# Attention and a routed feed-forward in one kernel: the order of work where one stage passes into the other, and when combine weights are sent

**Trace summary.** One profiled execution on the slowest core, in us unless ns is written; L12 is line 12 of the kernel. 1 busy time (PEld: TensorE's weight loads), 2 busy tenths in 40 slices (PEclk: granted clock), 3 DMA queues, 4 the chain that ended last, 5 costly groups with the idle time before them and its releaser, 6 DMA issues.

```text
span 248.8 us, 6409 instructions
## 1 busy us (share of the span) xinstructions
PE 221.1 (89%) x2411; PEld 144.5 (58%) x2413; DVE 171.3 (69%) x416; ACT 146.5 (59%) x228; POOL 115.4 (46%) x185
## 2 busy tenths in 40 slices
PE   8668899999999999998987699899989999939993
PEld 3335566666666767665654467676656666615661
DVE  6989799989899898988994467255999232221331
ACT  3235899888799797887878774764221332521231
POOL 2775067576567656662221000172684366324450
PEclk9999999999999999999999589997999999995998
DMA  7970000000000000000000000495900394077101
GB/s 207 286 202 4 3 3 7 3 3 3 4 3 3 3 3 1 4 4 3 3 3 0 3 0 3 114 226 129 218 0 0 100 228 101 5 180 157 45 0 42
DMA packets 17097, 14.32 MB, mean 58 GB/s; under 512 B 5017, under 2 KB 12780, under 8 KB 17068
## 3 DMA queue, kind: packets, MB, share of 16 engines
q1 hardware_dynamic: 16774, 13.48, 23.1%
q10 hardware_dynamic: 294, 0.44, 0.5%
HBM read 12.73 MB, written 1.18 MB: 56 GB/s over the span
## 4 chain that ended last, share of the span: by engine, by line
PE 58%; DVE 23%; issue 8%; ACT 6%; DMA 1%; POOL 1%; DVEq 0%; ACTq 0%; POOLq 0%
DVE negmax L619 11%; PE bank_st L1385 7%; PE bank_av L1385 6%; PE bank_av L1220 4%; PE bank_t L1362 4%; PE bank_s L1152 3%; PE bank_t L1165 3%; PE bank_t L1364 3%; PE bank_t L1363 3%; PE bank_s L1362 3%; PE bank_s L1364 3%; PE bank_s L1363 3%; PE bank_t L1193 2%; PE bank_st L1152 2%; DVE q2T L612 2%
## 5 line engine op out<-in xcount | busy, mean ns | idle before, releaser
L619 DVE TENSOR_REDUCE negmax<-bank_s 128x6 f32<-128x768 f32 x64 | 60.8, 950 | 5.9 <-PE bank_s L1181 5.3
L543 POOL TENSOR_TENSOR hid<-u,cb 128x512 f32<-128x512 f32 x32 | 40.9, 1293 | 43.7 <-DVE u L937 18.4
L1011 ACT ACTIVATE prob<-bank_st 128x768 f32<-128x768 f32 x64 | 52.1, 815 | 10.9 <-PE bank_st L1209 10.3
L1005 ACT COPY qkT<-bank_t 128x1024 bf16<-128x1024 bf16 x32 | 32.3, 1008 | 6.9 <-PE bank_t L1165 6.9
L937 DVE SCALAR_TENSOR_TENSOR u<-bank_t,bcol,s 128x512 f32<-128x512 f32 x18 | 13.5, 749 | 27.2 <-ACT s L1095 25.6
L1095 ACT ACTIVATE s<-bank_s,bcol 128x512 f32<-128x512 f32 x18 | 12.4, 688 | 28.3 <-PE bank_s L1364 28.3
L937 DVE SCALAR_TENSOR_TENSOR u<-bank_s,bcol,s 128x512 f32<-128x512 f32 x18 | 13.4, 747 | 21.9 <-ACT s L1095 12.9
L1095 ACT ACTIVATE s<-bank_t,bcol 128x512 f32<-128x512 f32 x18 | 12.4, 686 | 24.9 <-PE bank_t L1364 24.9
L1152 PE MATMUL bank_s<-maskb 64*128 64x128 bf16 x256 | 18.4, 219 | 9.5 <-DVE negmax L619 7.2
L462 POOL TENSOR_SCALAR qcat<-negmax 128x8 bf16<-128x8 f32 x28 | 6.5, 233 | 37.6 <-DVE negmax L626 37.6
L1152 PEld LDWEIGHTS bank_s<-maskb 64*128 64x128 bf16 x256 | 8.3, 94 | 23.7 <-issue 21.3
(11 more groups left out here) (177 smaller groups left out, 538.2 us busy)
## 6 DMA issues: line engine op xcount, KB each, us to landing
cb<-combine_scratch SPq DMA_DIRECT2D x32, 256.0 KB, 5.7
w<-We_in SPq DMA_DIRECT2D x3, 512.0 KB, 3.9
y_out<-w SPq DMA_DIRECT2D x4, 256.0 KB, 2.8
xs<-x_in SPq DMA_DIRECT2D x1, 896.0 KB, 6.5
cs<-ctx_in SPq DMA_DIRECT2D x1, 896.0 KB, 9.1
maskf<-masks_in ACTq DMA_DIRECT2D x1, 320.0 KB, 4.0
w<-ws_in SPq DMA_DIRECT2D x3, 64.0 KB, 3.9
xs<-x_in SPq DMA_DIRECT2D x1, 128.0 KB, 3.0
```

Of the source, the lines that this page charges most:

```text
L543: g.tensor_tensor(hid[:, r % H_BUFS, :], u[:, c % U_BUFS, :], cb[:, part % CB_BUFS, r % CB_STEP, :], ALU.mult).then_inc(hid_done, 1)
L619: v.tensor_reduce(negmax[:, j % 2, 2 * a:2 * a + 2, :], bank_s[:, :, 0:3 * P].rearrange("p h (n s) -> p h n s", s=P), AX_X, ALU.max, negat ...
L1005: s.copy(qkT[:, j, :, :], ps_t).then_inc(qk_ready, 1)
L1011: s.activation(prob[:, j % 2, 2 * a:2 * a + 2, :], bank_st[:, :, 0:3 * P], ACT.Exp).then_inc(exp_done, 1)
```

**Old kernel.**

- Time, median of 3: 252.22 us
- Profiled execution: 250.65 us, span 248.8 us
- PE busy: 221.1 us (89%)
- DVE / ACT / POOL busy: 171.3 / 146.5 / 115.4 us
- Mean granted TensorE clock: 0.963
- Chain that ended last: PE 58%, DVE 23%, issue 8%, ACT 6%
- Granted clock, 165 to 170 and 170 to 175 us: 0.87 and 0.78

**Reference program.**

```python
# x, ctx: 8 x 256 x 128 float32
x = x + tanh(g_xattn) * attention(layernorm(x), ctx, ctx)      # 16 heads of 8, ALiBi bias, causal mask as -inf
x = x + tanh(g_ffn) * ffn(layernorm(x))

def ffn(x):                                   # 2048 tokens, 16 experts of 128 -> 64 -> 128
    p = softmax(x @ gate_w.T)                 # selection on p + gate_b
    keep the 2 of 4 groups of experts with the largest sum of their two best
    idx = the 2 best experts in them; combine[t, idx] = p[t, idx]
    h = silu(x @ We1 + be1) * (x @ We3 + be3)             # of every expert
    y = sum over experts of combine * (h @ We2 + be2)
    z = (silu(x @ ws1 + bs1) * (x @ ws3 + bs3)) @ ws2 + bs2   # shared, width 128
    return y + z
```

**Patch.** The end of attention is put in another order on all engines: the four last exponents stand ahead of the first SiLU, the choice of experts for the first half of the tokens stands on VectorE ahead of the first gated product, and the normalising and transposing of batch 5 moves to steps 5 to 7, into another bank, so that the last copy of second queries no longer waits for it. The hidden products of chunk 0 are split in two. The combine weights of the four groups are transposed at t = 3, 4, 16, 17 (6, 8, 20, 27 before), outputs are finished at 14, 20, 29 (17, 22, 30), the down products catch up by t = 14, and the choice for the second half of the tokens starts at t = 12 (14). On the SyncE queue the weights of groups 1 and 2 stand ahead of the first output, those of group 3 ahead of the second. Inside attention, the merge of statistics in the third unit goes behind the copy of second queries, and the masks of the transposed scores go ahead of the wait for it.

```diff
--- before.py
+++ after.py
@@ -80,9 +80,9 @@
 CB_BUFS = 6
 LAG = 2
 DRAIN = 4
-WEIGHTS_AT = (6, 8, 20, 27)
-OUT_AT = (17, 22, 30)
-DOWNS = (0,) * 4 + (1,) * 9 + (2, 4, 5, 7, 9, 11, 13, 15, 17, 19, 21)
+WEIGHTS_AT = (3, 4, 16, 17)
+OUT_AT = (14, 20, 29)
+DOWNS = (0,) * 4 + (1,) * 5 + (2, 4, 6, 8, 10, 12)
 NB1 = 2 * CH + 1
 
 
@@ -342,6 +342,10 @@
 
             return b + (j - steps) // per, (j - steps) % per
 
+        def xt_target(group):
+
+            return ps_xt if group < EARLY - 1 else ps_xt_last[:, 0:SEQ] if group < EARLY else ps_xt_last
+
         def exists(b):
 
             return not isinstance(b, int) or 0 <= b < B
@@ -397,9 +401,11 @@
                                      source.to_broadcast([INTER, CB_STEP, TG])).then_inc(cb_in[n % CB_BUFS], 16)
 
             send_weights(0)
-            for g in range(NG):
-                if g + 1 < NG:
-                    send_weights(g + 1)
+            send_weights(1)
+            send_weights(2)
+            send_out(0)
+            send_weights(3)
+            for g in range(1, NG):
                 send_out(g)
             sp.wait_ge(out_sent, 16 * NG)
 
@@ -606,8 +612,6 @@
                     wait(dve, xt_done, b - 2)
                 if j == 1:
                     wait(dve, logit_done, min(b - 2, EARLY_LOGITS))
-                if n == UNITS - 1:
-                    dve.wait_ge(xt_done, EARLY)
                 wait(dve, st_done, 2 * n - 2)
                 v.tensor_copy(q2T[:, j % 2, :, :], ps_t2).then_inc(q2_ready, 1)
 
@@ -669,7 +673,7 @@
                 first, last_b = STAT_GROUPS[group]
                 dve.wait_ge(xth_ready, group + 1)
                 at = slice(SEQ * first, SEQ * last_b)
-                v.tensor_tensor(xTl[:, at], ps_xt_last if group == EARLY else ps_xt, xTh[:, at].bitcast(F32),
+                v.tensor_tensor(xTl[:, at], xt_target(group), xTh[:, at].bitcast(F32),
                                 ALU.subtract).then_inc(xtl_ready, 1)
 
 
@@ -854,8 +858,6 @@
                     if j == 2 and exists(b + 2):
                         tile_stats(b + 2, 0)
                         tile_stats(b + 2, 1)
-                        merge_stats(b + 2)
-                        variance(b + 2)
                     if b == B - 1 and j == 0:
                         softmax_end(0)
                     if b == B - 1 and j == 2:
@@ -867,6 +869,9 @@
                         merge_maxima(b, j)
                     if exists(pb):
                         second_q(pb, pj)
+                    if j == 2 and exists(b + 2):
+                        merge_stats(b + 2)
+                        variance(b + 2)
                     if b == 0:
                         row_hi, row_lo = shift_rows(j, odd)
                         dve.wait_ge(merge_done, j + 1)
@@ -947,37 +952,37 @@
             second_q(B - 1, 3)
             choose(0, 1)
             choose(0, 2)
-            gated(0)
-            low(EARLY - 1)
             choose(0, 3)
             unit_pair_out(B - 1, 1)
-            gated(1)
             choose(0, 4)
             choose(0, 5)
+            choose(0, 6)
+            gated(0)
+            choose(0, 7)
+            gated(1)
+            unit_pair_out(B - 1, 3)
             gated(2)
-            choose(0, 6)
-            choose(0, 7)
             gated(3)
-            unit_pair_out(B - 1, 3)
             for t in range(DRAIN, CHUNKS + LAG):
                 if t < CHUNKS:
                     gated(t)
+                if t == 4:
+                    tile_stats_2(EARLY)
                 if t == 5:
-                    tile_stats_2(EARLY)
-                if t == 6:
                     merge_stats_2(EARLY)
                     variance_2(EARLY)
-                if t == 8:
+                if t == 6:
                     shift_2(EARLY)
+                if t == 7:
+                    low(EARLY - 1)
                 if t == 10:
                     low(EARLY)
-                if t == 12:
+                if t == 11:
                     softmax_start(1)
-                if t == 13:
                     softmax_end(1)
-                if 14 <= t < 18:
-                    choose(1, 2 * t - 28)
-                    choose(1, 2 * t - 27)
+                if 12 <= t < 16:
+                    choose(1, 2 * t - 24)
+                    choose(1, 2 * t - 23)
                 if t - 1 in OUT_AT:
                     finish(OUT_AT.index(t - 1))
             finish(NG - 1)
@@ -1029,7 +1034,7 @@
                 first, last_b = STAT_GROUPS[group]
                 act.wait_ge(xt_done, group + 1)
                 act.wait_ge(q2_ready, min(UPB * (group + 3) + 1, UNITS))
-                s.copy(xTh[:, SEQ * first:SEQ * last_b], ps_xt_last if group == EARLY else ps_xt).then_inc(xth_ready, 1)
+                s.copy(xTh[:, SEQ * first:SEQ * last_b], xt_target(group)).then_inc(xth_ready, 1)
 
             def logit_copy(k):
                 act.wait_ge(logit_done, k + 1)
@@ -1107,26 +1112,27 @@
                 s.activation(yT, ps_y[g % 2], ACT.Identity, bias=bcol[:, 2 * CH:NB1]).then_inc(y_out, 1)
 
             exponent(B - 1, 2, 0)
-            normalised(EARLY - 1)
-            gate(0)
+            outputs(B - 1, 1)
             exponent(B - 1, 2, 1)
-            outputs(B - 1, 1)
             exponent(B - 1, 3, 0)
-            high(EARLY - 1)
-            gate(1)
             exponent(B - 1, 3, 1)
             outputs(B - 1, 2)
-            gate(2)
+            gate(0)
             outputs(B - 1, 3)
-            gate(3)
+            for c in range(1, DRAIN):
+                gate(c)
+            weights_out(0)
             for t in range(DRAIN, CHUNKS + LAG):
                 if t < CHUNKS:
                     gate(t)
-                if t == 8:
+                if t == 5:
+                    normalised(EARLY - 1)
+                if t == 7:
+                    high(EARLY - 1)
                     normalised(EARLY)
                 if t == 10:
                     high(EARLY)
-                if t == 12:
+                if t == 11:
                     softmax_exp(1)
                 if t in WEIGHTS_AT:
                     weights_out(WEIGHTS_AT.index(t))
@@ -1197,9 +1203,9 @@
             def scores_t(b, j, a):
 
                 n = UPB * b + j
-                pe.wait_ge(q2_ready, n + 1)
                 wait(pe, exp_done, 2 * n + a)
                 diagonal_masks(bank_st, 1)
+                pe.wait_ge(q2_ready, n + 1)
                 for p in range(2):
                     rows = slice(p * ROWS, p * ROWS + K_ST)
                     mm(bank_st[:, p, 0:SEQ], qkT[rows, j, a, SEQ:SEQ + P], q2T[rows, j % 2, a, :],
@@ -1244,9 +1250,10 @@
             def tokens_t(group):
                 first, last_b = STAT_GROUPS[group]
                 pe.wait_ge(xh_ready, group + 1)
-                if group == EARLY:
+                if group >= EARLY - 1:
                     pe.wait_ge(exp_done, 2 * UNITS)
-                target = ps_xt_last if group == EARLY else ps_xt
+                    wait(pe, xtl_ready, EARLY * (group - EARLY + 1))
+                target = xt_target(group)
                 for n in range(TPB * (last_b - first)):
                     last = transpose(target[:, n * P:(n + 1) * P], xh[:, TPB * first + n, :], ident)
                 last.then_inc(xt_done, 1)
@@ -1344,21 +1351,21 @@
                                      ident)
                 last.then_inc(ct_done, 1)
 
-            def hidden(c):
+            def hidden(c, parts=(0, 1)):
                 g, k, slot = c // CH, expert_of(c), c % SLOTS
                 tokens = slice(TG * g, TG * (g + 1))
                 wait(pe, u_done, c - SLOTS + 1)
-                if c == 0:
+                if c == 0 and 0 in parts:
                     pe.wait_ge(w_ready, 2)
                     pe.wait_ge(max_done, 2 * UNITS)
                 if c == 1:
                     pe.wait_ge(qk_ready, UNITS)
                     pe.wait_ge(q2_ready, UNITS)
-                    pe.wait_ge(xtl_ready, EARLY)
+                    pe.wait_ge(xtl_ready, EARLY - 1)
                 if c % CH == 0:
                     pe.wait_ge(xtl_ready, min(2 * g + 2, len(STAT_GROUPS)))
-                for m, done in enumerate((h1_done, h3_done)):
-                    target = ps_h[slot][m]
+                for m in parts:
+                    target, done = ps_h[slot][m], (h1_done, h3_done)[m]
                     mm(target, w13h[:, m, k, :], xTh[:, tokens], start=True, stop=False)
                     mm(target, w13h[:, m, k, :], xTl[:, tokens], start=False, stop=False)
                     mm(target, w13l[:, m, k, :], xTh[:, tokens], start=False, stop=True).then_inc(done, 1)
@@ -1393,28 +1400,31 @@
                 last.then_inc(yt_done, 1)
 
             scores_t(B - 1, 2, 0)
+            values(B - 1, 1, 1)
             outputs(B - 1, 0)
-            hidden(0)
             scores_t(B - 1, 2, 1)
             second(B - 1, 3, 1)
-            tokens_t(EARLY - 1)
-            values(B - 1, 1, 1)
+            hidden(0, (0,))
```

(14 more changed lines are left out.)

**Estimate beforehand.** TensorE, nearly gapless elsewhere in the expert stage, carries the reachable time at the fourth token group and the end of attention. 252.2 - 7.5 - 4.0 - 1.0 = 239.7, stated as 239.5 us; range 233.5 to 245.5 us.

**After the run.** Faster: a run takes 3.6% less time than it did.

The changed kernel takes 242.07 us (median of 4 runs, 241.88 to 243.01) beside 251.58 us of the kernel before (249.83 to 252.71) on the same chip: ratio 0.9635, 95% interval 0.9569 to 0.9701. The forecast was 239.5 us, with a range of 233.5 to 245.5 us.

A forecast was written before the change was run, and what follows sets the result against it.

The forecast's parts named there:

- The two larger terms: Gains forecast at the fourth token group, 7.5 us, and at the end of attention, 4.0 us net.
- the third: Between 158 and 172 us: earlier weights give 2.5 us, GpSimd catching up costs 1.5 us; 1.0 us net gain.
- The fourth group's gap: Fourth token group: earlier weights remove TensorE's whole 4.4 us gap and 3.1 us of slowed work, 7.5 us.
- The end of attention: End of attention: fewer table loads and no token-transposition wait give 4.5 us; 0.5 us charged for the choice.
- The charge of 0.5 us: Before the first gated product: the choice takes 6.5 us, but TensorE has other work, so 0.5 us is lost.
- The middle: Between 158 and 172 us: weights sent five steps earlier gain 2.5 us, less 1.5 us while GpSimd catches up.
- five steps earlier: Between 158 and 172 us: how much sooner the weights would be sent, said to give 2.5 us.
- GpSimd as the limit of the catch-up: Middle stretch: two down products a step make GpSimd the limit for some steps, 1.29 us each; 1.5 us charged.
- The strongest counter-case: First gated products: choice stalls TensorE some 6 us, half clock follows, early drain waits for GpSimd; no gain, 254 us.

The follow-up runs named there:

- the end of attention alone: Changed kernel with its steps of weights, outputs, down products and order of sends put back as before; second choice still at t=12: 246.94 us, ratio 0.9859.

**Why the prediction held, and where its terms were off.**

The time lay in the range, 2.6 us above the point. The two larger terms held; the third came out with the wrong sign, and the range, 12 us wide, had room for it. **The main cause of the gain is one transfer.** In the kernel before, the combine weights of the fourth group of tokens were transposed only at step 27, where their first use stands too. GpSimd waited 7.95 us for the broadcast, TensorE stood 4.4 us and ran 7 us at a granted clock of 0.56. Moved to step 24 in the kernel before, with nothing else changed, this took the time from 250.75 to 243.14 us; moved back to step 27 in the changed kernel, it took it from 242.07 to 248.87 us. So it is 6.8 to 7.6 us of the 9.5.

- *The fourth group's gap: 7.5 us forecast.* Right: 7.6 us by the one-number change (6.9 us by its trace), 6.8 us by taking it back. The forecast added the gap (4.4 us) and the slow clock behind it (7 us times 0.44), and both vanished. The size of the second part isn't fixed: with the transposition back at step 27 the gap was 4.70 us and the clock over the next 7 us 0.76.
- *The end of attention: 4.5 us gained, less 0.5 us for the choice in front of the first gated product.* Right in size: with this part alone the kernel took 246.94 us, 3.8 us under the one before. ScalarE has one table load of 1.28 us where it had five, and TensorE's busy time from 135 to 140 us rose from 1.52 to 4.63 us. The kernel before had two waits of TensorE there, of 2.38 us for exponents behind the table loads and of 1.09 us for the transposed tokens; both are gone in the changed kernel. What each was worth isn't shown, since no run took one away without the other. The Trainium skill, page "ScalarE: Activation LUTs", section "What ACT_TABLE_LOAD costs", gives about 1283 ns for the load, and the trace agrees; it adds a drain of about 1380 ns for every switch, which this trace doesn't show, for the SiLU behind the load of 137.34 starts at 138.63. The forecast put the whole choice, 6.5 us, ahead of the first gated product; 18 of its 21 steps stand there (134.39 to 140.75), three behind. The charge of 0.5 us was on the low side: TensorE stood 1.84 us for that product. With the product put two pieces of the choice earlier the gap fell to 0.61 us, and 1.58 us appeared at the next chunk.
- *The middle: 2.5 us gained by sending weights earlier, less 1.5 us while GpSimd catches up.* This is the step that failed. The two parts above add up to 11.4 us, and the whole change gave 9.5 us: the rest lost 1.9 us (2.6 us by the traces) where 1.0 us was forecast as gain. The forecast said "five steps earlier"; the four transpositions moved by 3, 4, 4 and 10 steps. I had looked at which chunk wants the weights, and not at what the transposition itself waits for. At step 16 it needs the end of the choice of experts on VectorE and the bank of the first output, which VectorE frees behind the choice. TensorE stood 2.6 us, its weight loads 3.0 us, and then it ran 3 us at half clock.
- *What the middle gives without its waits.* With the third and fourth weights one step later the kernel took 240.02 us, and with the first output also sent ahead of the third group's weights 237.43 us, 13.1 us under the kernel before. That is 1.7 us more than the two parts, so without these two waits the rest of the schedule gains a little more than the 1.0 us forecast for it (an estimate, since it takes the parts as adding up). With the weights one step later, the "weights ahead of outputs" part of the change is a loss where it puts the third group's weights before an output that had been ready: behind them the output left so late that VectorE waited 4.71 us for the single output buffer, and TensorE 1.49 us. In the changed kernel itself VectorE waited only 0.8 us for that buffer. Not all of the loss by the traces is the schedule: 1.6 us of it is clock that fell in the changed kernel behind the 1.84 us wait at the end of attention, and didn't fall behind the same wait with that part alone. How much of this is in the medians isn't known.
- *GpSimd as the limit of the catch-up.* The forecast charged 1.5 us for it. In the changed kernel GpSimd works without a pause from 154.89 to 163.61 us to catch up, but TensorE is busy all of 155 to 165 us, and over 150 to 240 us GpSimd waits 33.0 us in all for u, the gated products, and 1.6 us for the transfer: it was no limit. It does delay VectorE. Two choice steps that take 0.29 us by themselves took 1.29 and 1.28 us where a GpSimd product of the same length had just begun (178.70 and 182.38), and three earlier ones took 1.17, 1.27 and 0.83 us instead of 0.19, 0.18 and 0.29 (171.35, 172.55 and 176.16): 4.6 us in all, more than the hole of 2.6 us. This kernel's choice runs late for that reason as well; no run here took those overlaps away, so their share of the hole is open.
- *The strongest counter-case*, TensorE standing some 6 us for the first choice and the early drain waiting for GpSimd, was right that VectorE's choice can hold TensorE, but the first choice cost 1.84 us and the drain no wait; what cost most was the second choice, at step 16.

**What to carry to other kernels.**

When a transfer is sent earlier, look up every wait of the step that produces it, the bank it writes included: the third group's weights, transposed one step too early, made TensorE stand 2.6 us here. A gap of TensorE is priced together with the slow clock that may stand behind it, as a range: behind gaps of 4.42 and 4.70 us the clock over 7 us was 0.56 and 0.76, and behind one of 1.84 us over 5 us 0.66 in one kernel and 1.00 in another. And when one queue carries both loads and a result that leaves the only buffer of its kind, try sending a result that is ready before the loads: here, with the third and fourth weights one step later, it took the time from 240.02 to 237.43 us.

**What the runs showed of the hardware.**

- In the changed kernel a VectorE operation of 0.29 us with two inputs took 1.28 to 1.29 us when it started 0.14 to 0.15 us behind a GpSimd product of 1.28 us; both end within 0.2 us of each other. A reduction with one input took 0.42 us both beside such a product (175.70) and in the first choice (135.24). The Trainium skill, page "SBUF — State Buffer", section "Terms", says that the two engines share a port pair that one of them holds for a whole instruction; these rows agree.
- The same wait need not cost the same clock. With the end of attention alone TensorE stood 1.84 us for the same gated product as in the changed kernel, and the granted clock from 140 to 145 us was 1.00; in the changed kernel it was 0.66. Up to there both have the same order, so what made the difference is open.
- The clock also fell with no gap in front. From 162.53 to 165.3 us the changed kernel runs the 24 products of the second half's logits, 16 columns wide, back to back; TensorE is busy all 5 us from 165 to 170, and the granted clock there is 0.66. The clock fell behind these products in seven of the eight traces. In the eighth, the end of attention alone, they run from 159.36 to 162.2 us as densely, and the clock was 1.00 from 160 to 170 us.
